# Layer 0 attention: splitting queries and keys on 128 rows, DMA placement, and full-height maxima products

### What is the reference?

```python
x = L0_attn_x
x = _layernorm(x + _L0_attn_ref(x, Wq, Wk, Wv, Wo), axis=-1)
...
q = (x @ Wq).reshape(B, L, H, DH)        # B, L = 4, 512; H, DH = 16, 64
k = (x @ Wk).reshape(B, L, KV, DH)       # KV = 4
v = (x @ Wv).reshape(B, L, KV, DH)
q = q * cos + _rotate_half(q) * sin
k = k * cos + _rotate_half(k) * sin
qg = q.reshape(B, L, KV, G, DH)          # G = 4
attn = jnp.einsum('bqkgd,bskd->bkgqs', qg, k) * scale
attn = jax.nn.softmax(attn, axis=-1)
out = jnp.einsum('bkgqs,bskd->bqkgd', attn, v).reshape(B, L, H * DH)
return out @ Wo
```

### What does the change do?

High and low parts are made by one instruction each on all 128 partitions (`q_hi`, `q_rest`, `k_rest`), in place of one for each 64-row half. Six DMAs for a unit's queries (four of the high part, into `q_split` and `q_max`, and two of the low part) and two for a key head's low part put them into the operands; ScalarE's copy into `q_max` is gone. A maxima product reads all 128 rows of `q_split` (high and low parts) against all 128 rows of `k_hi`, in place of 64 rows of the high part alone. Maxima products stand one at a step and not in twos, head by head, and the key projection stands ahead of the second one. GpSimd no longer waits for its own low parts before it goes on.

```diff
                 q = [("q", rope, 0)] if is_real(rope) else []
                 k = [("k", rope, 0)] if is_real(rope) and keyed(rope) else []
                 m = [("m", ahead, s) for s in range(A_STEPS)] if is_real(ahead) else []
-                return q + m[0:2] + k + out + m[2:]
+                return q + m[0:1] + k + m[1:2] + out + m[2:]
 
             def first_use(b, p):
 
...
                 elif what == "k":
                     mm = nc.tensor.matmul(out[:, :], wk[:, kv, :], env.xT[:, bass.ts(b, SEQ)], start=True, stop=True)
                 elif what == "m":
-                    qt, h = divmod(s, 2)
+                    h, qt = divmod(s, TPS)
                     if s == 0:
-                        wait_unit(pe, q_low, (b, p), 2, 2)
+                        pe.wait_ge(q_placed[p % Q_SLOTS], 96 * rounds((b, p)))
                         wait_keys(pe, k_high, (b, p), 1)
-                    mm = nc.tensor.matmul(out[:, :], q_split[p % Q_SLOTS][half[h], h, qt * P:(qt + 1) * P], k_hi[kv][half[h], :],
+                    mm = nc.tensor.matmul(out[:, :], q_split[p % Q_SLOTS][:, h, qt * P:(qt + 1) * P], k_hi[kv][:, :],
                                           start=True, stop=True)
                 else:
                     pe.wait_ge(taken, count(n) - since + SHARED - 1)
...
                     ins = nc.vector.tensor_tensor(turned[:, :], src[:, :], sin[:, :], ALU.mult)
                 elif what == "m":
                     dve.wait_ge(put, count(n) + 1)
-                    col = TPS * (s % 2) + s // 2
-                    ins = nc.vector.tensor_reduce(rowmax[p % 2][:, col:col + 1], src[:, :], AX.X, ALU.max)
+                    ins = nc.vector.tensor_reduce(rowmax[p % 2][:, s:s + 1], src[:, :], AX.X, ALU.max)
                 else:
                     last = at(b, p, -2)
                     if is_real(last):
...
                 else:
                     wait_keys(pool, k_swapped, unit, 64)
                 if what == "q":
-                    wait_unit(pool, q_copied, at(b, p, -2), 2, 2)
+                    wait_unit(pool, q_low, at(b, p, -2), 1, 1)
                     nc.gpsimd.tensor_tensor(q_f[p % 2][:, :], q_t[0][:, :], q_t[1][:, :], ALU.add).then_inc(q_added, 1)
                 else:
-                    wait_keys(pool, k_low, at(b, p, -PAIRS_PER_KV), 2)
+                    wait_keys(pool, k_low, at(b, p, -PAIRS_PER_KV), 1)
                     nc.gpsimd.tensor_tensor(k_f[:, :], k_t[0][:, :], k_t[1][:, :], ALU.add).then_inc(k_added, 1)
 
             def act_q_high(act, unit):
                 b, p = unit
                 wait_unit(act, q_added, unit, 1, 1)
                 wait_unit(act, e_ready, at(b, p, -Q_SLOTS), A_STEPS, A_STEPS)
-                for h in range(2):
-                    nc.scalar.copy(q_split[p % Q_SLOTS][half[h], h, :], q_f[p % 2][half[h], :]).then_inc(q_high, 1)
+                wait_placed(act, at(b, p, -2))
+                nc.scalar.copy(q_hi[p % 2][:, :], q_f[p % 2][:, :]).then_inc(q_high, 1)
 
             def pool_q_low(pool, unit):
                 b, p = unit
-                wait_unit(pool, q_added, unit, 1, 1)
-                if keyed(unit):
-                    wait_keys(pool, k_added, unit, 1)
-                wait_unit(pool, q_high, unit, 2, 2)
-                split = q_split[p % Q_SLOTS]
+                wait_unit(pool, q_high, unit, 1, 1)
+                wait_placed(pool, at(b, p, -2))
+                nc.gpsimd.tensor_tensor(q_rest[p % 2][:, :], q_f[p % 2][:, :], q_hi[p % 2][:, :], ALU.subtract).then_inc(q_low, 1)
+
+            def wait_placed(eng, unit):
+                if is_real(unit):
+                    eng.wait_ge(q_placed[unit[1] % Q_SLOTS], 96 * rounds(unit))
+
+            def sp_place_high(sp, unit):
+                p = unit[1]
+                wait_unit(sp, q_high, unit, 1, 1)
                 for h in range(2):
-                    nc.gpsimd.tensor_tensor(split[rest[h], h, :], q_f[p % 2][half[h], :], split[half[h], h, :], ALU.subtract).then_inc(q_low, 1)
-
-            def act_q_copy(act, unit):
+                    for dst in (q_split, q_max):
+                        sp.dma_start(dst[p % Q_SLOTS][half[h], h, :].bitcast(F32), q_hi[p % 2][half[h], :].bitcast(F32)).then_inc(q_placed[p % Q_SLOTS], 16)
+
+            def sp_place_low(sp, unit):
                 p = unit[1]
-                wait_unit(act, q_low, unit, 2, 2)
+                wait_unit(sp, q_low, unit, 1, 1)
                 for h in range(2):
-                    nc.scalar.copy(q_max[p % Q_SLOTS][half[h], h, :], q_split[p % Q_SLOTS][half[h], h, :]).then_inc(q_copied, 1)
+                    sp.dma_start(q_split[p % Q_SLOTS][rest[h], h, :].bitcast(F32), q_rest[p % 2][half[h], :].bitcast(F32)).then_inc(q_placed[p % Q_SLOTS], 16)
+
+            def sp_place_keys(sp, unit):
+                kv = unit[1] // PAIRS_PER_KV
+                wait_keys(sp, k_low, unit, 1)
+                for h in range(2):
+                    sp.dma_start(k_lo[kv][half[h], h, :].bitcast(F32), k_rest[half[h], :].bitcast(F32)).then_inc(k_placed[kv], 16)
 
             def act_k_high(act, unit):
                 b, p = unit
...
             def pool_k_low(pool, unit):
                 kv = unit[1] // PAIRS_PER_KV
                 wait_keys(pool, k_high, unit, 1)
-                for h in range(2):
-                    nc.gpsimd.tensor_tensor(k_lo[kv][half[h], h, :], k_f[half[h], :], k_hi[kv][half[h], :], ALU.subtract).then_inc(k_low, 1)
+                last = at(*unit, -PAIRS_PER_KV)
+                if is_real(last):
+                    pool.wait_ge(k_placed[last[1] // PAIRS_PER_KV], 32 * (last[0] + 1))
+                nc.gpsimd.tensor_tensor(k_rest[:, :], k_f[:, :], k_hi[kv][:, :], ALU.subtract).then_inc(k_low, 1)
 
             def pe_e(pe, b, p, s):
                 (kt, h), kv, slot = divmod(s, 2), p // PAIRS_PER_KV, p % Q_SLOTS
                 keys = slice(kt * P, (kt + 1) * P)
                 if s == 0:
-                    wait_unit(pe, q_copied, (b, p), 2, 2)
-                    wait_keys(pe, k_low, (b, p), 2)
+                    pe.wait_ge(k_placed[kv], 32 * (b + 1))
                     pe.wait_ge(m_rows[slot], 32 * rounds((b, p)))
                 if s == SUM_AT + 1:
                     wait_unit(pe, s_kept, at(b, p, -1), 1, 1)
...
                 nc.tensor.matmul(y_bank[:, :], wo[:, p, :], o_n[p % 2][:, :], start=p == 0, stop=p == PAIRS - 1).then_inc(y_step, 1)
 
             def step_of(use):
-                return {("turn", 0): 2, ("q", 0): 0, ("k", 0): 1}.get((use[0], use[2]), use[2] // 2 * 2)
+                return {("turn", 0): 2, ("q", 0): 0, ("k", 0): 1}.get((use[0], use[2]), use[2])
 
             def pe_unit(pe, b, p):
                 for s in range(A_STEPS):
...
                         act_q_high(act, rope)
                     if s == 4 and is_real(rope) and keyed(rope):
                         act_k_high(act, rope)
-                    if s == 6 and is_real(rope):
-                        act_q_copy(act, rope)
 
             def act_sum(act, unit):
                 p = unit[1]
...
                 wait_unit(pool, s_ready, at(b, p, -2), 1, 1)
                 pool_total(pool, (b, p), 1)
                 if is_real(rope):
-                    pool.wait_ge(pool_step, 2 * number((b, p)) + 1)
                     pool_q_low(pool, rope)
-                    wait_unit(pool, q_low, rope, 2, 2)
                     if keyed(rope):
                         pool_k_low(pool, rope)
-                        wait_keys(pool, k_low, rope, 2)
                 pool_total(pool, (b, p), 2)
 
             def pool_total(pool, unit, kt):
...
                         sp_swap(sp, rope, numbered(b, p), what)
                 if is_real(turn):
                     sp_maxima(sp, use_of(numbered(b, p), "turn", 0), turn)
+                if is_real(rope):
+                    sp_place_high(sp, rope)
+                    sp_place_low(sp, rope)
+                    if keyed(rope):
+                        sp_place_keys(sp, rope)
                 if is_real(rope) and keyed(rope):
                     sp_values(sp, rope)
 
```

More of the change, by code:

```diff
@@ L1869, in attention64 @@
             k_f = sc.sb("k_f", [P, SEQ])
+            q_hi = [sc.sb(f"q_hi{i}", [P, SEQ], F32R) for i in range(2)]
+            q_rest = [sc.sb(f"q_rest{i}", [P, SEQ], F32R) for i in range(2)]
+            k_rest = sc.sb("k_rest", [P, SEQ], F32R)
             q_split = [sc.sb(f"q_split{i}", [P, 2, SEQ], F32R) for i in range(Q_SLOTS)]
@@ L1882, in attention64 @@
             ones = sc.sb("ones", [P, A_DH])
-            names = ("loaded v_ready v_kept set put taken q_added q_high q_low q_copied k_added k_high k_low e_ready exp_done pv_done "
+            names = ("loaded v_ready v_kept set put taken q_added q_high q_low k_added k_high k_low e_ready exp_done pv_done "
                      "pool_step summed s_ready s_kept inverted normed y_step y_kept q_swapped k_swapped")
```

(11 more changed lines are left out.)

### What did one profiled run look like?

The page is one execution under the profiler, slowest core; times in us unless marked ns, Lnnn a source line. Parts: engine busy times, 40 slices in busy tenths (PEclk is TensorE's granted clock), DMA queues, the critical chain, the costliest instruction groups (busy, mean ns, idle before and its releaser), DMA issues. The chain is left out here.

```text
span 2335.9 us, 30293 instructions
## 1 busy us (share of the span) xinstructions
PE 1823.6 (78%) x8948; PEld 871.4 (37%) x8962; DVE 1657.4 (71%) x3703; ACT 1045.8 (45%) x2043; POOL 900.9 (39%) x739
## 2 busy tenths in 40 slices
PE   4888888888374999569987955998656888839997
PEld 2333333333161334323334422335412333427775
DVE  4666666675555884279964767882378999879998
ACT  2444444454232565018871002662156666335552
POOL 3777777776202222210000131221105666534443
PEclk7999999999585998669997977997677888859997
DMA  3101111110004110141100013110011000020000
GB/s 98 33 23 30 28 27 25 32 27 5 28 1 133 42 43 10 56 135 36 43 10 0 1 49 123 43 36 2 20 27 28 0 0 0 0 92 1 0 0 19
DMA packets 80091, 76.27 MB, mean 33 GB/s; under 512 B 24066, under 2 KB 68612, under 8 KB 79332
## 3 DMA queue, kind: packets, MB, share of 16 engines
q1 hardware_dynamic: 79972, 74.81, 11.0%
HBM read 36.49 MB, written 19.92 MB: 24 GB/s over the span
## 5 line engine op out<-in xcount | busy, mean ns | idle before, releaser
L538 PE MATMUL bank<-stg_k_st,stg_q_st 48*128 48x512 bf16 (+3 forms) x768 | 172.7, 350 | 51.4 <-PEq L266 46.4
L2192 ACT ACTIVATE l0a_core_probs<-bank 128x512 f32<-128x512 f32 x256 | 147.0, 597 | 115.6 <-PE bank L2110 114.1
L2033 DVE TENSOR_REDUCE l0a_core_rowmax<-bank 128x1 f32<-128x512 f32 x256 | 163.9, 683 | 46.0 <-PE bank L2010 43.5
L1503 POOL TENSOR_TENSOR l3scan_hc<-l3scan_state,l3scan_c_sb 128x512 f32<-128x512 f32 x128 | 162.1, 1269 | 84.4 <-DVE l3scan_state L1485 76.5
L554 PE MATMUL bank<-stg_q_st,stg_k_st 64*128 64x512 bf16 (+3 forms) x768 | 166.7, 336 | 26.6 <-ACT l1a_core_probs L610 7.6
L1443 PE MATMUL bank<-l3scan_hc,ident 128*128 128x512 f32 x256 | 155.6, 700 | 29.5 <-DVE l3m_zs L1495 21.0
L591 DVE TENSOR_REDUCE l1f_core_rowmax<-bank 128x1 f32<-128x512 f32 x256 | 154.3, 670 | 11.1 <-PE bank L538 11.1
L2109 PE MATMUL bank<-l0a_core_q_split,l0a_core_k_hi 128*128 128x512 f32 x256 | 141.4, 552 | 23.0 <-ACT l0a_core_probs L2192 22.1
L610 ACT ACTIVATE l1f_core_probs<-bank 128x512 f32<-128x512 f32 x256 | 137.9, 601 | 45.5 <-PE bank L554 42.3
L2237 POOL TENSOR_TENSOR l0a_core_total<-l0a_core_total,l0a_core_probs 128x1024 f32<-128x1024 f32 x64 | 151.1, 2361 | 11.9 <-POOL l0a_core_k_lo L2094 2.7
L1485 DVE TENSOR_TENSOR_SCAN l3scan_state<-l3scan_decay,bank 128x512 f32<-128x512 f32 x128 | 153.9, 1207 | 1.5 <-ACT l3scan_decay L1465 1.5
(11 more groups left out here) (494 smaller groups left out, 4170.8 us busy)
## 6 DMA issues: line engine op xcount, KB each, us to landing
l0a_core_q_t<-l0a_core_q_t SPq DMA_DIRECT2D x128, 64.0 KB, 2.0
l3g_w<-in_l3f_w SPq DMA_DIRECT2D x18, 256.0 KB, 5.6
l0a_core_k_t<-l0a_core_k_t SPq DMA_DIRECT2D x64, 64.0 KB, 2.0
stg_q_st<-l1a_q_scr SPq DMA_DIRECT2D x32, 96.0 KB, 2.5
stg_k_st<-l1a_k_scr SPq DMA_DIRECT2D x32, 96.0 KB, 2.5
stg_q_st<-l1f_q_scr SPq DMA_DIRECT2D x32, 96.0 KB, 2.5
stg_k_st<-l1f_k_scr SPq DMA_DIRECT2D x32, 96.0 KB, 2.5
stg_q_st<-l2a_q_scr SPq DMA_DIRECT2D x32, 96.0 KB, 2.5
```

The costliest lines, as they stand in the source:

```text
L538: nc.tensor.matmul(bank_of["m", n][:, 0:keys_to(qt)], q_st[g][half(r), j, qt * P:(qt + 1) * P], k_st[g][half(r), j, 0:keys_to(qt)], start= ...
L1503: nc.gpsimd.tensor_tensor(hc[n % HC_RING][:, :], state[n % RING][:, :], c_sb[n % RING][:, :], ALU.mult).then_inc(hc_done, 1)
L2033: ins = nc.vector.tensor_reduce(rowmax[p % 2][:, col:col + 1], src[:, :], AX.X, ALU.max)
L2192: nc.scalar.activation(probs[p % 2][:, kt, h, :], e_bank[(p + s + (s >= SUM_AT)) % 2][:, :], ACT.Exp, scale=scale).then_inc(exp_done, 1)
```

### What were the times without the change?

| quantity | value |
|---|---|
| median of 3 runs | 2324.97 us (2321.46 to 2326.8) |
| profiled execution: own time / span | 2337.6 us / 2335.9 us |
| PE busy over the span | 1823.6 us (78%) |
| DVE busy | 1657.4 us (71%) |
| ACT busy | 1045.8 us (45%) |
| POOL busy | 900.9 us (39%) |
| granted TensorE clock, mean | 0.855 |
| POOL adding exponentials in layer 0 (L2237, 96 additions) | 227.1 us |
| POOL low parts of queries (L2076, 64 x 1271 ns) | 81.3 us |
| POOL low parts of keys (L2094, 32 x 1270 ns) | 40.6 us |
| ACT high parts (L2066, 64 x 618 ns) | 39.5 us |
| ACT copies into `q_max` (L2082, 64 x 617 ns) | 39.5 us |
| PE maxima products (L2010, 256) | 73.2 us |

### What was expected?

Layer 0 attention was taken to be bound by a loop through GpSimd, not an engine's full load. Units giving 59 us, less 4 us lost in the start, made 55 us: 2270 us, range 2240 to 2305 us.

### Faster or slower?

The kernel now needs 1.3% less time.

The changed kernel takes 2292.78 us, the median of 4 runs (2292.16 to 2296.91), against 2323.74 us before; the ratio is 0.9868 with a 95% interval of 0.9847 to 0.9889. It gained 31 us.

A forecast was written before the change was run, and what follows sets the result against it.

The forecast's parts named there:

- the low parts that GpSimd makes: GpSimd's loop in layer 0 attention: halved low parts take 1.3 us out of every unit, 2.6 us out of a keyed one.
- ScalarE's stop for GpSimd in the middle of the exponentials: ScalarE in each unit: the stop goes with its copy; copy and half the high parts together are 1.9 us a unit.
- Maxima products cost the same columns: Maxima products on TensorE: full-height ones were to cost the same columns as before; no time was given.
- One at a step fills PE's waits for exponentials better: Order of maxima products on TensorE: one at a step was to fill its waits for exponentials better; no size given.
- The keyed unit: Unit that also prepares keys: 15.9 us expected against 18.96 us read, its first maxima product starting some 1.2 us later.
- The other unit: Unit that prepares no keys: 13.8 us expected against 14.4 us, with TensorE becoming the limit near 14 us.
- The sum over units: Layer 0 attention: 29.7 against 33.4 us for two units, over 16 such twos 59 us less.
- The start: Start of layer 0 attention: 4 us lost, because placements stand ahead of the next swap.
- The strongest way to the other side: Placements queueing with swaps and maxima hold the first maxima product 5 us or more: 2355 us; slower had chance 0.09.

### Why was the prediction right in its sign and 24 us too high in its gain?

Forecast were 2270 us and a gain of 55 us; measured were 2292.78 us and a gain of 31 us. The time lies within the stated range of 2240 to 2305 us, but several terms of the sum were mis-sized, and one step was wrong in its mechanism.

**The main cause was named: the low parts that GpSimd makes.** The forecast had GpSimd's loop set the length of a keyed unit (one that also prepares keys), with low query parts and low key parts of 2.62 us each between two additions of exponentials that TensorE waits for. One instruction on 128 rows takes the time of one on 64 (1276 against 1271 ns), so both pieces halve. With each low part made twice again and all else as changed, the kernel took 2321.0 us, 28.2 us more than the changed kernel: nearly the whole gain of 31 us. In parts that is less clear-cut. The change gained 43 us in the units and lost 12 us in the start, and the doubled work took back 22 us in the units and delayed the start by 5.0 us more. It did so while TensorE's wait for GpSimd's total stayed at 2.1 us (28.5 us in the kernel before): the low part was now placed later, and the wait for it grew. So GpSimd's time for the low parts is shown to count; that it worked before by the wait for the total, as forecast, is read from the trace.

**ScalarE's stop for GpSimd in the middle of the exponentials was named, but got no price.** TensorE waited 22.1 us for exponentials over layer 0 attention in the kernel before, and 1.7 us in the changed kernel. It still waited 1.7 us with the low parts made twice, and 29.8 us with full-height products and the new order but the old GpSimd and ScalarE work. In that last kernel a keyed unit took 18.48 us; with the low parts made twice, 17.32 us; in the changed kernel, 16.51 us. So 1.16 us of a keyed unit go with ScalarE's lighter work, the waits dropped on GpSimd and the placement (the DMAs that put the parts into the operands), against 0.80 us with the low parts. In the other units the same step costs 0.59 us (14.00 to 14.59 us), before the low parts give 0.76 us. No run took these three apart: the changed kernel with ScalarE's copy put back was not tried.

Two units, a keyed one and another, went from 33.42 to 30.34 us. Of these 3.08 us, 0.65 came with full height, 0.29 with the new order, 0.57 with the three things just named, and 1.57 with the halved low parts. The steps were not taken in another order, so the shares are those of this one, and 0.29 and 0.57 us are too small against the scatter from unit to unit to be settled.

**"Maxima products cost the same columns": the step that was wrong in its mechanism.** Their columns were the same, but not what they do to TensorE. Two 64-row products on different halves of the rows ran side by side in 0.50 us, and products of 64 rows between products of 128 rows cost a gap: from one logits product to the next took 1.10 us with two of them between, 1.09 us with one, and 0.70 us with one at full height. The Trainium skill, "TensorE: Matmul & The Clock Gate", section "Part 3: Packing small matmuls — row/col tiling", says that products that use different row groups of the array run at the same time. The trace agrees (two in 0.50 us, one in 0.49 us). The Trainium skill, "TensorEngine Tiling (Array Packing)", section "Key Properties", says that "Changing tiling mode (not just tile) drains the TensorE". The 0.4 us around a single 64-row product agree with it, though the trace doesn't show a drain as such.

**"One at a step fills PE's waits for exponentials better": not so by itself.** (PE is TensorE.) The new order alone, at 64 rows, cost 42 us (2367.33 us). By an estimate from the lengths of the units, some 24 us are the gaps of products that lost their partner, and some 19 us a lower granted clock in the units that are not keyed; why it was lower is not shown. With full height the order gave 6 us, within the scatter, and TensorE's waits for exponentials did not shrink by it (25.3 us without it, 29.8 us with it). The order did no harm only where full height came with it.

**The keyed unit came to 16.5 us and not 15.9.** The forecast took a swap's row of 2.46 us as the time in which four DMAs land. That row is the time in which SyncE issues the four: each takes 0.6 us, and each lands 2.0 us after its own issue, so all four land after about 3.8 us, an estimate from these two figures. The forecast had the first maxima product start 1.2 us later than before. Counted from GpSimd's start on the low query part it started 1.6 us later, after 4.39 us (310.32 to 314.71) and not 2.75 us (320.52 to 323.27). The rest of the miss, as the trace reads, is what this wait cost; no run tried it by itself. TensorE's 2.85 us of waiting for the total were taken as slack; 2.52 us of waiting for the placement took their place, and behind it the granted clock fell to 1.2 GHz for a while, so that it was 0.90 over the keyed units. With that wait removed and 64-row products put back, the keyed unit fell to 15.19 us at a granted clock of 1.00, although these products made TensorE the limit at 100% busy.

**The other unit met its number by luck:** 13.83 us against a forecast of 13.8. The forecast started from 14.4 us and had halved GpSimd work uncover TensorE's limit. In the mean these units took 14.98 us, and TensorE was very nearly their limit already. In one of 14.37 us it was busy for 14.14 us (first columns: PE, PEld; last ones: granted clock, DMA share, GB/s):

```profile
230.61:244.98 14.37, 14.14 (x52) 5.76 (x51) 11.66 (x18) 7.64 (x14) 10.15 (x6) 1.00 0.09 23
```

What shortened them was TensorE's own work: full-height products alone brought them to 14.28 us, and the new order with them to 14.00 us.

**The sum over units was taken too wide.** The saving was counted in 16 pairs of a keyed unit and another; the last units prepare no further queries, and only 14 pairs carry it. What follows them shrank by 0.35 us. So the units gave 43.1 us and not 59: 8.7 us less from the rate (3.08 against 3.7 us, 14 times), the rest from the count. Part of the rate is its base: the one keyed unit that was read took 18.96 us, the mean of all 18.44 us.

**The start was the largest single miss in proportion:** 4 us forecast, 12.2 us measured (ScalarE's first copy of a unit's sum at 90.08 and not 77.86 us). The direction was named, placements ahead of the next swap, but not that it happens three times over and holds the first maxima rows too, which went out at 64.45 us and not at 52.09 us. With the swaps and these rows put ahead in SyncE's order they went out at 54.19 us, the first copy came at 82.54 us, and the kernel took 2280.5 us.

The strongest way to the other side, a first maxima product held 5 us or more, did not come about: the wait was 2.52 us in the unit shown.

### What carries over to other kernels?

Where an engine's instruction costs the same on 64 as on 128 rows, make the full-height one and let DMA move the halves, if the engine stands in the loop; then look for where the DMA's landing, and its place in an in-order queue, come back as a wait, in the first units above all. Before matmuls of a smaller height are spread among full ones, read the distance between the starts of the full ones in the timeline: two that ran side by side here cost what one did, so splitting such a pair was a loss, and making single ones full-height was cheaper than keeping them small. A count of units that carry a saving is the count of units that do the work, not of all.

### What did the runs show that was not expected?

A product of 64 rows between products of 128 rows costs 0.4 us more than one that reads twice the rows: three products in 1.09 us against 0.70 us. In the changed kernel without its placement wait, eight of them a unit made TensorE the limit of the whole stage, at 100% busy and a granted clock of 1.00, while the faster kernel ran at 92.5% and 0.95: the higher clock came with the slower kernel, and busy time was no measure of use.

Changing only the order of the same instructions cost 42 us of 2325, more than the whole change gained. By the estimate above, not quite half of it came by way of the granted clock, in units where TensorE had no pause at all: 20.4 us at 0.77 against 16.1 us at 1.00 for the same work. In the changed kernel too the keyed units, with their wait of 2.52 us, ran at 0.90, and the others at 1.00; so a short wait may cost more than its own length, which no run tried by itself.
